# Experts' values held stationary and the output kept channel-major, conv softmax sums from a column of ones, and new orders, in a hybrid of convolutional attention, attention and experts

### Which function is being tuned?

```
# 1 attention over the 256 tokens of a batch, D = 16
s    = (x Wf + bf) (x Wg + bg)^T
x    = gamma * softmax(s) (x Wh + bh) Wv + bv + x
# 2 on t = layernorm(x): 8 heads of 16 channels, then a small feed-forward
c    = cos(h + theta); cp = cumprod(c); cp[0] = prod(c[1:])
x1   = layernorm(t + concat(softmax(cp cp^T / 4) cp) W_comb^T + b_comb)
q    = cos(x1[:8]) * cos(phi)
x    = x + layernorm(x1 + relu(q W1^T + b1) W2^T + b2)
# 3 on t = layernorm(x): 32 experts with H = 32, the best 2 of each token
sel  = sigmoid(t expert_sel^T);  w = the two largest of sel, else 0
x    = x + sum_e w[e] * relu(t keys[e]) values[e]
```

### Which lines change?

Four things change. **Values stationary**: in `moe_out` the values are the operand that is loaded and the 256 routed rows of HWT move, so the sum in `moe_ps` has channels on partitions; `OB` adds `XTT`, which is the input channel-major, and `XTT` is now held until OB is made. The output tensor is channel-major, and is turned back after the kernel. **Ones column**: `HW` has a 129th column of ones, so the context matmul gives the row sums too; `accum_out` goes, and the reciprocal is taken in conv_output from PSUM, at its head. **Zeros**: the two lists of idle matmuls (38 and 14) become one of 54, on `hidden_ps[1]`, and those behind a moe_spread wait until its turned weights were copied (`s_wT`). **Orders**: every table of `ORDER` is dealt anew, and ScalarE's two waits at moe_select change places.

```diff
-        "warm_early": (3, 5, 6, 8, 9, ...
-        "warm_late": (232, 236, 240, 241, ...
+        "warm": (2, 3, 4, 8, 9, ...
...
-        HW = sb("HW", [P, 2, TB, C])
+        HW = sb("HW", [P, 2, TB, C + 1])
...
-        OB = sb("OB", [P, 2, TB, C])
+        OB = sb("OB", [P, 2, N])
...
-                sp.dma_start(ov[b], OB[:, b % 2]).then_inc(stored[b % 2], 16)
+                sp.dma_start(out[b], OB[:, b % 2, :]).then_inc(stored[b % 2], 16)
...
-            def warm_early(i):
+            def warm(i):
+                at = ORDER["tensor"]["warm"][i]
+                turned = sum(p < at for p in ORDER["tensor"]["moe_spread"])
+                if turned:
+                    pe.wait_ge(s_wT, turned)
                 keep_clock(hidden_ps[1], 1)
-
-            def warm_late(i):
-                keep_clock(sc_ps[0], 1)
...
-                        last = mm(conv_bank(b)[:, t * C:(t + 1) * C], ETs[:, b % 2, m, t * P:(t + 1) * P],
+                        last = mm(conv_bank(b)[:, t * (C + 1):(t + 1) * (C + 1)], ETs[:, b % 2, m, t * P:(t + 1) * P],
                                   HW[:, b % 2, m, :], start=(m == 0), stop=(m == TB - 1))
...
-                    for t in range(TB):
-                        last = mm(moe_ps[:, t * C:(t + 1) * C], HWT[:, k % 4, t * P:(t + 1) * P], val_sb[:, k, :],
-                                  start=(k == 0 and t == 0), stop=(k == EB - 1), skip_group_check=True)
+                    last = mm(moe_ps[:, 0:N], val_sb[:, k, :], HWT[:, k % 4, :], start=(k == 0), stop=(k == EB - 1),
+                              skip_group_check=True)
...
-                    last = fn(EA[:, b % 2, t, :], conv_bank(b)[:, t * N:(t + 1) * N], ACT.Exp, bias=nmx[:, b, t:t + 1],
-                              accum_out=den[:, b, t:t + 1])
+                    last = fn(EA[:, b % 2, t, :], conv_bank(b)[:, t * N:(t + 1) * N], ACT.Exp, bias=nmx[:, b, t:t + 1])
...
-                    act.wait_ge(s_keys_ps, EB // 2 * (b - 3))
+                    act.wait_ge(s_out_sb, b - 3)
...
             def moe_select(b):
+                act.wait_ge(s_u_rstd, b + 1)
                 act.wait_ge(s_sel_ps, b + 1)
-                act.wait_ge(s_u_rstd, b + 1)
...
-            def conv_turn(b):
-                dve.wait_ge(s_cexp, b + 1)
-                V.reciprocal(rden[:, b, :], den[:, b, :]).then_inc(s_crden, 1)
-
             def conv_output(b):
                 dve.wait_ge(s_O_ps, b + 1)
+                v = conv_bank(b)[:, 0:TB * (C + 1)].rearrange("p (t k) -> p t k", t=TB)
+                V.reciprocal(rden[:, b, :], v[:, :, C]).then_inc(s_crden, 1)
...
-                V.tensor_tensor(OB[:, b % 2], tb_of(moe_ps[:, 0:TB * C]), T1[:, b], ALU.add).then_inc(s_out_sb, 1)
+                V.tensor_tensor(OB[:, b % 2, :], moe_ps[:, 0:N], XTT[:, b % 4, :], ALU.add).then_inc(s_out_sb, 1)
...
+            G.memset(HW[:, :, :, C:C + 1], 1.0).then_inc(s_ones_set, 1)
```

More of the change, by code:

```diff
@@ L42 @@
[L42 to L50, removed]
@@ new lines @@
+        "conv_stack": (5, 11, 28, 38, 57, 108, 135, 160),
+        "prep_sel": (6,),
+        "conv_scores": (7, 15, 31, 50, 76, 113, 139, 166),
+        "conv_turn": (13, 21, 39, 62, 85, 116, 142, 174),
+        "conv_output": (16, 23, 41, 65, 89, 119, 145, 178),
+        "prep_keys": (22, 48),
+        "attn_transpose": (34, 54, 81, 104, 129, 154, 170, 194),
[7 rows of a table added]
+        "attn_turn": (59, 74, 105, 124, 150, 176, 199, 219),
+        "attn_back": (61, 78, 109, 131, 153, 180, 203, 221),
+        "attn_combine": (64, 82, 112, 136, 161, 183, 206, 225),
@@ new lines @@
+        "ffn_transpose": (75, 98, 126, 158, 185, 205, 222, 237),
+        "ffn_hidden0": (77, 106, 132, 162, 189, 208, 224, 239),
+        "ffn_hidden1": (80, 110, 137, 165, 191, 210, 226, 242),
+        "ffn_output": (83, 114, 140, 169, 193, 213, 228, 245),
+        "moe_transpose": (91, 120, 148, 177, 200, 218, 232, 250),
+        "moe_select": (93, 123, 151, 179, 202, 220, 234, 252),
+        "moe_pair0": (96, 143, 181, 198, 223, 236, 255, 261),
+        "moe_spread": (102, 134, 163, 188, 211, 230, 243, 256),
[3 rows of a table added]
@@ L80 @@
-        "ffn_hidden1": (40, 59, 80, 101, 123, 135, 145, 152),
-        "moe_transpose": (46, 68, 88, 109, 128, 139, 148, 154),
-        "moe_select": (50, 71, 90, 112, 130, 140, 149, 155),
-        "moe_spread": (56, 77, 97, 118, 134, 146, 153, 156),
+        "conv_project": (0, 1, 7, 12, 22, 54, 73, 91),
+        "conv_scores": (2, 4, 11, 25, 41, 62, 82, 105),
+        "conv_turn": (3, 8, 15, 28, 44, 65, 84, 108),
+        "prep_sel": (5,),
+        "prep_phi": (6,),
+        "proj_cos": (9, 17, 33, 50, 67, 86, 93, 120),
@@ new lines @@
+        "proj_split": (10, 19, 37, 52, 72, 90, 97, 123),
+        "prep_keys": (13, 21),
[5 rows of a table added]
+        "attn_back": (27, 39, 59, 75, 92, 112, 127, 141),
+        "ffn_norm": (30, 42, 63, 80, 103, 115, 131, 144),
+        "ffn_cos": (32, 49, 70, 88, 111, 122, 136, 146),
+        "prep_w1": (35,),
+        "ffn_transpose": (36, 55, 74, 96, 116, 130, 142, 150),
+        "ffn_hidden0": (38, 57, 76, 99, 119, 132, 143, 151),
+        "ffn_hidden1": (40, 60, 79, 102, 121, 134, 145, 152),
+        "moe_transpose": (46, 68, 89, 110, 126, 139, 148, 154),
@@ L100 @@
-        "attn_combine": (37, 48, 73, 94, 123, 138, 154, 170),
-        "ffn_norm": (38, 54, 76, 97, 129, 142, 159, 171),
-        "ffn_angle": (39, 57, 80, 100, 132, 146, 160, 173),
-        "ffn_output": (50, 72, 98, 124, 150, 162, 174, 184),
-        "norm_second": (51, 74, 99, 126, 151, 163, 176, 185),
-        "norm_third": (55, 78, 102, 130, 153, 164, 178, 187),
-        "moe_select": (62, 84, 110, 136, 156, 168, 182, 189),
-        "moe_topk": (64, 90, 112, 137, 157, 169, 183, 190),
[4 rows of a table removed]
-        "moe_output": (91, 120, 147, 167, 179, 191, 196, 201),
+        "conv_output": (7, 14, 23, 36, 50, 72, 94, 124),
@@ L113 @@
+        "ffn_norm": (37, 48, 71, 91, 116, 134, 150, 163),
+        "ffn_angle": (38, 52, 73, 95, 121, 136, 152, 165),
+        "ffn_output": (46, 67, 92, 117, 139, 153, 166, 175),
+        "norm_second": (47, 68, 93, 119, 141, 155, 168, 177),
+        "norm_third": (49, 70, 99, 123, 145, 156, 169, 179),
+        "moe_select": (54, 78, 109, 128, 148, 159, 172, 181),
+        "moe_topk": (57, 83, 110, 129, 149, 162, 173, 182),
[4 rows of a table added]
+        "moe_output": (85, 120, 142, 157, 171, 183, 188, 193),
     },
@@ L559, in conv_output @@
             def conv_output(b):
+                if b == 0:
+                    pe.wait_ge(s_ones_set, 4)
                 pe.wait_ge(s_ET, b + 1)
@@ L944, in conv_output @@
                 for t in range(TB):
-                    last = V.scalar_tensor_tensor(out=T0[:, b, t, :], in0=conv_bank(b)[:, t * C:(t + 1) * C],
+                    last = V.scalar_tensor_tensor(out=T0[:, b, t, :], in0=v[:, t, 0:C],
                                                   scalar=rden[:, b, t:t + 1], in1=XR[:, b, t, :], op0=ALU.mult, op1=ALU.add)
```

97 lines of the change are left out of this document (36 added, 61 removed), and 37 rows, old and new, of the table ORDER.

### What did one profiled run look like?

One profiled execution on the slowest core, in us unless ns is written; L12 is line 12 of the kernel. 1 busy time (PEld: TensorE's weight loads), 2 busy tenths in 40 slices (PEclk: granted clock), 3 DMA queues, 4 the chain that ended last, 5 costly groups with the idle time before them and its releaser, 6 DMA issues.

```text
span 207.0 us, 4473 instructions
## 1 busy us (share of the span) xinstructions
PE 185.2 (89%) x1520; PEld 137.8 (67%) x1528; DVE 132.4 (64%) x459; ACT 117.2 (57%) x236; POOL 93.9 (45%) x244
## 2 busy tenths in 40 slices
PE   7999898897888999899889999999979959889994
PEld 3665444556555779677778686877757946776883
DVE  1257877467786889669774878669565641874332
ACT  2146697897897774886399689476634333010000
POOL 6736486855777255666243563653142530120000
PEclk9999999999999999999999999999996996999999
DMA  6980000000000800090029000800920550194600
GB/s 153 360 280 0 5 2 0 5 0 3 0 0 16 195 6 0 6 204 3 2 51 187 5 0 30 182 0 8 203 54 0 135 104 0 29 198 112 136 25 25
DMA packets 8199, 14.09 MB, mean 68 GB/s; under 512 B 1120, under 2 KB 6640, under 8 KB 7152
## 3 DMA queue, kind: packets, MB, share of 16 engines
q1 hardware_dynamic: 7872, 13.65, 27.2%
q10 hardware_dynamic: 304, 0.16, 0.3%
HBM read 12.49 MB, written 1.31 MB: 67 GB/s over the span
## 4 chain that ended last, share of the span: by engine, by line
PE 56%; ACT 11%; DVE 11%; POOL 10%; issue 8%; DMA 2%; SPq 1%; POOLq 0%; DVEq 0%; ACTq 0%
PE hidden_ps L708 13%; PE moe_ps L691 10%; PE sc_ps L595 7%; PE ffn_ps L658 6%; ACT EB_ L787 5%; PE attn_ps L607 3%; POOL rstd L1153 3%; DMA pb_sb<-in_pb 2%; PE hidden_ps L485 2%; PE attn_ps L630 2%; PE conv_ps L563 2%; PE sc_ps L485 1%; PE ffn_ps L649 1%; PE ffn_ps L673 1%; ACT L773 1%
## 5 line engine op out<-in xcount | busy, mean ns | idle before, releaser
L787 ACT ACTIVATE EB_<-sc_ps 128x1024 f32<-128x1024 f32 x32 | 32.8, 1025 | 10.4 <-PE sc_ps L595 10.2
L708 PE MATMUL hidden_ps<-XTT,keys_sb 128*128 128x256 f32 x128 | 36.5, 410 | 0.0
L691 PEld LDWEIGHTS moe_ps<-val_sb,HWT 128*128 128x128 f32 x256 | 33.4, 193 | 2.6 <-issue 0.4
L1102 DVE SCALAR_TENSOR_TENSOR HWT<-hidden_ps,WB 128x512 f32<-128x512 f32 x32 | 22.0, 686 | 19.9 <-PE hidden_ps L708 17.7
L691 PE MATMUL moe_ps<-val_sb,HWT 128*128 128x128 f32 x256 | 34.1, 277 | 0.2 <-DVE HWT L1102 0.2
L708 PEld LDWEIGHTS hidden_ps<-XTT,keys_sb 128*128 128x128 f32 x128 | 22.9, 199 | 5.2 <-issue 1.5
L595 PE MATMUL sc_ps<-HLT 32*128 32x256 f16 x256 | 19.5, 269 | 3.8 <-ACT EB_ L787 3.3
L1151 POOL TENSOR_SCALAR var<-mv 128x2 f32<-128x2 f32 x24 | 5.0, 209 | 37.7 <-DVE mv L872 36.9
L595 PEld LDWEIGHTS sc_ps<-HLT 32*128 32x128 f16 x256 | 10.3, 92 | 11.4 <-issue 8.0
L1153 POOL TENSOR_TENSOR rstd<-var,minushalf 128x2 f32<-128x2 f32 x24 | 16.8, 702 | 2.0
L607 PE MATMUL attn_ps<-EB_,PA 128*32 128x256 f32 x256 | 16.5, 384 | 1.1 <-ACT EB_ L787 0.6
(11 more groups left out here) (178 smaller groups left out, 381.4 us busy)
## 6 DMA issues: line engine op xcount, KB each, us to landing
WB<-w_dram SPq DMA_DIRECT2D x32, 256.0 KB, 4.7
XT<-in_xT SPq DMA_DIRECT2D x8, 128.0 KB, 4.9
out<-OB SPq DMA_DIRECT2D x8, 128.0 KB, 2.0
X<-in_x SPq DMA_DIRECT2D x7, 128.0 KB, 4.8
keys_raw<-in_keys SPq DMA_DIRECT2D x1, 512.0 KB, 5.4
val_sb<-in_values SPq DMA_DIRECT2D x1, 512.0 KB, 6.2
pb_sb<-in_pb SPq DMA_DIRECT2D x1, 464.0 KB, 4.8
w2T_sb<-in_w2T SPq DMA_DIRECT2D x1, 256.0 KB, 4.8
```

Source lines behind the costliest of these rows:

```text
L691: last = mm(moe_ps[:, t * C:(t + 1) * C], HWT[:, k % 4, t * P:(t + 1) * P], val_sb[:, k, :], start=(k == 0 and t == 0), stop=(k == EB - 1) ...
L708: last = mm(hidden_ps[0][:, i * N:(i + 1) * N], keys_sb[:, k * EPB:(k + 1) * EPB, :].rearrange("p e h -> p (e h)"), XTT[:, b % 4, :], star ...
L787: fn(EB_[:, 2 * p:2 * p + 2, :, :].rearrange("p h t n -> p (h t n)"), both_ps[:, :], ACT.Exp, scale=1.0 / math.sqrt(DK)).then_inc(s_prob, 1)
L1102: V.scalar_tensor_tensor(out=HWT[:, half, :].rearrange("p i n -> p (i n)"), in0=hidden_ps[0][:, :], scalar=0.0, in1=WB[:, b % 2, 2 * q:2 * ...
```

### How fast was the old version?

| | |
|---|---|
| median of 3 runs | 207.96 us (207.11 to 209.72) |
| the profiled execution | 208.85 us |
| its span, first to last instruction | 207.0 us |
| mean granted clock of TensorE | 0.982 |
| busy: PE, PEld | 185.2 us (89%), 137.8 us (67%) |
| busy: DVE, ACT, POOL | 132.4 us (64%), 117.2 us (57%), 93.9 us (45%) |

### What did the forecast say?

Bounds: a nearly full TensorE queue from 60 to 150 us, then two ffn_ps chain passes and the tail. Terms -0.3 - 1.2 - 0.8 - 0.9 + 0.7 = -2.5 took 207.96 to 205.5 us, range 201.5 to 209.5.

### Did it help?

New time over old: 0.9644, so faster.

The changed kernel took 201.16 us (median of 4 runs, 199.82 to 202.54); the kernel before took 208.78 beside it. The ratio is 0.9644, 95% interval 0.954 to 0.9748. A second series gave 201.3 us and 0.9689 (0.9633 to 0.9745). The forecast was 205.5, range 201.5 to 209.5: the direction was right, the gain three times as large. The profiled execution lasted 201.93 us with a span of 200.1; that of before 208.85 and 207.0.

The account below looks back on a forecast made before the run.

Parts of the forecast that it names:

- The middle: Orders from 60 to 150 us: 0, since a full queue does the same work; ends -1.6 and +1.8 us.
- Late order of batches 5 and 6: Selection of batch 5 no longer behind pair0 (0.3), second hidden half of batch 6 no longer behind a pair (0.5): -0.8 us.
- Table load of SE of batch 6: ScalarE's load ahead of batch 6's selection exponentials starts sooner, behind an earlier selection matmul instead of rstd: -1.2 us.
- Late order of batch 7: ffn_output -1.2, norm_second behind a HWT +1.15, first hidden half no longer waiting and possible full clock -0.85: together -0.9 us.
- the sign named ahead: ffn_transpose of batch 7 would come some 1.5 to 2 us earlier, counted from attn_context1 of batch 7.
- Early order: Table loads for batch 3's cosines and batch 2's last attention exp come later, delaying TensorE: +0.7 us, ends 0 and 1.3.
- Values: Expert value matmuls, 4 issues of 256 columns instead of 8 of 128, 0.87 us per pair: -0.3 us.
- ones column: Accumulator reads leave ScalarE, but the reciprocal now stands behind the context matmul; on batch 0's path these cancel: 0.
- tail: From batch 7's last spread to the end, 19.4 us: the weights' DRAM trip of 9.0 us decides, so 0.
- The full clock: Rival: late clock drops vanish (-1.5 and -0.4) and the stretch before 150 us wins 1.0: 202.6 us, chance 0.28.
- The middle loses: Rival: exps waiting for VectorE let TensorE run empty twice before 150 us, +3.5: 209.0 us, chance 0.20.
- The weight loads: Rival: loads do not overlap, so 16 pairs save 64 loads of 0.13 us, -8.3: 197.2 us, chance 0.04.

Follow-up runs that it names:

- the hybrid up to T0: Kernel before with its old code, new order up to ffn_transpose of batch 0 and old order behind it: 207.71 us, ratio 0.9963.

### Why was the prediction wrong?

**The middle, 0 (bound -1.6): the step that failed most.** It took the idle time of one stretch of 16 us for the bound of the whole. The same view had three more stretches with idle time, 2.1 us together:

```profile
64.00:80.00 16.00, 15.39 (x153) 12.03 (x152) 12.57 (x40) 12.52 (x27) 9.22 (x24) 1.00 0.32 70
80.00:96.00 16.00, 15.31 (x156) 12.14 (x155) 12.32 (x48) 11.21 (x25) 9.22 (x22) 1.00 0.33 69
128.00:144.00 16.00, 15.16 (x123) 12.38 (x121) 12.00 (x43) 9.85 (x22) 8.11 (x19) 1.00 0.29 67
```

From 64 to 144 us that is 4.0 us of idle time, from T0 to C7 6.45; the new order leaves 3.90 with the same work, and the stretch is 2.4 to 2.7 us shorter. From ffn_transpose of batch 1 on, about where the forecast's middle begins, it is even 3.7 shorter (87.89 us to C7 before, 84.19 now). "A full queue does the same work in either order" was right, and that it was full was not. What went are waits for ScalarE. Whom TensorE waited for from there to C7 (us in total, times, longest; `EB_` are attention's exponentials, `HID` the hidden layer), before (61.7 to 149.17 us):

```profile
PE sc_ps L595 <- ACT EB_ L787: 1.6, 3, 0.7
PE ffn_ps L638 <- ACT SE L819: 0.9, 1, 0.9
PE attn_ps L607 <- ACT EB_ L787: 0.6, 1, 0.6
PE ffn_ps L649 <- ACT HID L807: 0.5, 1, 0.5
```

And now (64.1 to 147.87):

```profile
PE sc_ps L594 <- ACT EB_ L784: 0.5, 2, 0.3
PE attn_ps L614 <- ACT CT L790: 0.2, 1, 0.2
```

So 3.6 us of waits for ScalarE became 0.7. All sixteen traces show this, by which of the two orders they have there, but that the wait for SE also goes where the old order has the swapped waits. Which moves in the queues did it was not tried one by one.

**Late order of batches 5 and 6, -0.8: mis-sized, and in part for a wrong reason.** C7 to T6 gained 1.9, where 0.3 was kept: the selection's wait for OB went altogether, since VectorE's OB and norm_second of batch 5 moved up too; I looked at TensorE's move, and at VectorE only for what could hold it up. The 0.5 for the second hidden half was not the order: from T6 to ffn_output of batch 6 the old order takes 3.83 us at full clock (155.23 to 159.06), the new one 4.17. What was lost there before was the clock.

**Table load of SE of batch 6, -1.2: right.** ffn_output of batch 6 to T7 took 10.53 us before (10.57 at full clock with all edits) and 9.45 now, -1.1. The selection's earlier place carries most of it: the new orders with the old waits took 9.73 us there, so 0.3 are the swapped waits, which alone gave too little to tell from nothing.

**Late order of batch 7, -0.9: right in sum** (-1.0). ffn_output came 1.96 sooner behind T7, 1.24 of it the clock; norm_second gave 0.99 back, where 1.15 was forecast. At full clock the order itself loses 0.18. The idle matmuls there account for that: without them T7 to S7 took 14.78 us, 0.37 less than in the changed kernel, though the end came no sooner (19.9 us from S7 on instead of 19.4). ffn_transpose of batch 7, counted from C7, came 4.2 us sooner, where the sign named ahead was 1.5 to 2.

**Early order, +0.7: right where it looked, wrong as a term of the sum.** The loss is there: T0 to ffn_transpose of batch 1 took 14.14 us before and 15.13 now, 14.0 to 14.5 in all traces of the old order there and 15.1 to 15.2 in those of the new one. But the middle made up for it, and the order in front of T0, for which I saw no gain, gave 0.8 us (the hybrid up to T0, with 0 to 1.5 as its interval). Whether its steps or its idle matmuls did that was not tried apart.

**Values -0.3, ones column 0, tail 0: right to within what can be told.** The chain shows 0.86 for a pair's values, as forecast; the run of the values alone shows no gain, and its interval ends at -0.2 us. The ones column had no run of its own; all edits together are worth 0 to 0.7% by their interval. From the end of the last spread to the end of the span it took 19.0 us instead of 19.4.

**The rivals.** The full clock was a separate case with 0.28; it should have been a term. Its size in the timed runs is known only roughly, some 0.9 us by the idle matmuls in the kernel before. With 0.8 in front of T0, 2.4 in the middle and 2.5 late (the last two at full clock) that makes 6.6 of the 7.2 us by which the medians of the new orders with the old code and of the kernel before differ; I don't assign the rest. So 202.6 came close, but mostly by the wrong parts, which was luck. "The middle loses" did not happen: C7 came 1.3 us sooner, even behind an early drop of the clock. The weight loads were out by L, as argued. The Trainium skill ("TensorE: Matmul & The Clock Gate", Part 3, The mechanism) has it that loads overlap running matmuls only where the row groups differ. By that, loads that fill all row groups aren't hidden. The runs of this kernel show otherwise: half of the value matmuls' loads went and the ratio was 1.0026. The same section of the Trainium skill also names a background weight buffer as a target of a load that is pulled ahead; no run here shows which of the two it is.
